# Turning the rows of the routed blocks and of a layer-norm by DMA in a mixer, MoE and attention kernel

### Which function is being tuned?

```python
x = L0_attn_a_x                                   # (16, 256, 128) float32
x = x + attn_a(_layernorm(x), W_q, W_k, W_v)      # a gated mixer
x = x + ffn(_layernorm(x), gate_w, gate_b, ...)   # the layer-norm and the routed blocks of the first stage
x = x + attn_b(_layernorm(x), qkv_w, ...)         # 16 heads of 8
x = x + ffn(_layernorm(x), gate_w, gate_b, ...)   # the routed blocks of the second stage, same weights

def _mlp(x, w1, b1, w2, b2):
    h = jax.nn.gelu(jnp.einsum('bsd,di->bsi', x, w1) + b1)      # d = 128, i = 512
    return jnp.einsum('bsi,id->bsd', h, w2) + b2

def ffn(x, ...):
    router_probs = softmax(einsum('bsd,de->bse', x, gate_w) + gate_b)   # 8 experts
    expert_values, expert_indices = top_k(router_probs, k=2)            # then normed to sum 1
    # weighted sum of the two chosen experts' _mlp, plus one shared _mlp of every row
    return x + _mlp(x, shared) + moe_out
```

### Which lines change?

Every block's rows are turned by `dma_start_transpose` on SyncE's queue: in the first stage from the gathered buffer to `xg` (two transfers per block), in the second directly from memory to `xg` (one per block, with a small transfer for the rows' other fields). The same is done once per group of eight tiles in the layer-norm. TensorE's turnings and the copies out of PSUM go. SyncE's loops over blocks are unrolled. In the diff, `hlc` is a dense view of the normed rows.

```diff
+        def gathered_rows(n, u):
+            return xg_laid[u], 16 * BT * (n // 4 + 1)
+        def loaded_rows(n, u):
+            return xg_laid[u], 16 * BT * len(range(u, NBLK, 4)) + 16 * (n // 4 + 1)
+        def turned_rows(u):
+            return xg[:, u, :].rearrange("p (h r) -> p h r", h=2)
...
                 for g in range(NG):
                     sp.wait_ge(l.lo, g + 1)
-                    sp.dma_start(group(rows, g), group(hl, g)[:, :, 0:2 * D]).then_inc(m.rows_out, 16)
+                    sp.dma_start_transpose(group(xT, g).rearrange("p t (h r) -> p (t h) r", h=2),
+                                           group(hlc, g).rearrange("p t n -> p (t n)")).then_inc(x_in[g], 16)
+                    sp.dma_start(group(rows, g), group(hlc, g)).then_inc(m.rows_out, 16)
...
-                with sp.Fori(0, LOOPED) as i:
-                    for u in range(4):
-                        store(4 * i + u, u)
-                for u in range(REST):
-                    store(4 * LOOPED + u, u)
+                def lay(n, u, i):
+                    if n >= 4:
+                        sp.wait_ge(m.up, m.ahead + n - 3)
+                    sp.wait_ge(m.rows[u], 16 * BT * (i + 1))
+                    for t in range(BT):
+                        sp.dma_start_transpose(turned_rows(u)[:, :, t * P:(t + 1) * P], grow[:, BT * u + t, :])\
+                            .then_inc(xg_laid[u], 16)
+                for u in range(4):
+                    lay(u, u, 0)
+                for n in range(NBLK):
+                    if n + 4 < NBLK:
+                        lay(n + 4, n % 4, n // 4 + 1)
+                    store(n, n % 4)
...
                 def fetch(n, v, row):
-                    if not (isinstance(n, int) and n < 4):
-                        sp.wait_ge(moe[1].turn, n - 3)
+                    if n >= 4:
+                        sp.wait_ge(moe[1].up, moe[1].ahead + n - 3)
                         sp.wait_ge(Post.didx, n - 3)
-                    sp.dma_start(erow[:, v, :, :], block_rows(row)).then_inc(Post.load[v], 16)
+                    sp.dma_start_transpose(turned_rows(v), region_dram[ds(row, BR), 0:2 * D]).then_inc(xg_laid[v], 16)
+                    sp.dma_start(erow[:, v, :, 2 * D:RW], block_rows(row)[:, :, 2 * D:RW]).then_inc(Post.load[v], 16)
...
                 def fetch_rows(f):
                     if f >= 4:
-                        pool.wait_ge(m.turn, f - 3)
+                        pool.wait_ge(*gathered_rows(f - 4, f % 4))
...
                 for b in range(NBATCH):
-                    pe.wait_ge(*copied(b))
-                    if b + GB < NBATCH:
-                        turn(b + GB, b % GB, b // GB + 1)
+                    if b % GB == 0:
+                        pe.wait_ge(x_in[b // GB], 2 * 16)
                     last = logits(b)
...
-                def turn(n, u, i):
...
-                            last = pe.transpose(TB[u % 2][:, o:o + P],
-                                                grow[:, BT * u + t, f] if r == 0 else erow[:, u, t, f], ident16[:, :])
-                    last.then_inc(m.turn, 1)
                 def up_routed(n, u, e):
-                    pe.wait_ge(m.xg, n + 1)
+                    pe.wait_ge(*(gathered_rows if r == 0 else loaded_rows)(n, u))
                     up(m.ahead + n, u, e, xg[:, u, 0:BR], xg[:, u, BR:2 * BR])
...
-                def copy_out(n, u):
-                    act.wait_ge(m.turn, n + 1)
-                    act.activation(xg[:, u, :], TB[u % 2][:, 0:2 * BR], ACT.Copy).then_inc(m.xg, 1)
```

More of the change, by code:

```diff
@@ L203, in build @@
             :, T * E:T * E + NBLK * E].rearrange("p (n e) -> p n e", n=NBLK)
+        hlc = hl[:, :, :].rearrange("p t n -> p (t n)")[:, 0:T * 2 * D].rearrange("p (t n) -> p t n", t=T)
         hl_dest = hl[:, :, :].rearrange("p t n -> p (t n)").bitcast(I32).rearrange(
@@ L303, in build @@
             xT = sem("ln_xT")
-            xTv = sem("ln_xTv")
             added = sem("ln_added")
@@ L383, in __init__ @@
                 self.y = sem(f"m{r}_y")
-                self.turn = sem(f"m{r}_turn")
-                self.xg = sem(f"m{r}_xg")
                 self.y_out = [sem(f"m{r}_y_out{u}") for u in range(4)]
@@ L388, in __init__ @@
                 self.last = sem(f"m{r}_last")
[L390 to L396, removed]
         def qkv_bank(b, c):
@@ L417, in build @@
         moe = [Moe(r) for r in range(2)]
+        xg_laid = [sem(f"xg_laid{u}") for u in range(4)]
+        def gathered_rows(n, u):
[4 more added lines that the diff above has]
+            return xg[:, u, :].rearrange("p (h r) -> p h r", h=2)
         def landed(n):
@@ L647, in fetch @@
                 def fetch(n, v, row):
-                    if not (isinstance(n, int) and n < 4):
-                        sp.wait_ge(moe[1].turn, n - 3)
+                    if n >= 4:
+                        sp.wait_ge(moe[1].up, moe[1].ahead + n - 3)
                         sp.wait_ge(Post.didx, n - 3)
-                    sp.dma_start(erow[:, v, :, :], block_rows(row)).then_inc(Post.load[v], 16)
[L653 to L662, removed]
+                    sp.dma_start_transpose(turned_rows(v), region_dram[ds(row, BR), 0:2 * D]).then_inc(xg_laid[v], 16)
+                    sp.dma_start(erow[:, v, :, 2 * D:RW], block_rows(row)[:, :, 2 * D:RW]).then_inc(Post.load[v], 16)
+                for n in range(NBLK):
+                    if n % 4 == 0:
+                        rows = registers(brow_i, n, min(4, NBLK - n), E * ER)
+                    fetch(n, n % 4, rows[n % 4])
             def lay_high(b):
@@ L1025, in _, with norm_logits @@
             pe.wait_ge(const_made, 1)
[L1027 to L1037, removed]
+            def norm_logits():
                 def logits(b):
@@ L1048, in logits @@
                     return last
-                for b in range(GB):
-                    turn(b, b, 0)
                 for b in range(NBATCH):
-                    pe.wait_ge(*copied(b))
-                    if b + GB < NBATCH:
-                        turn(b + GB, b % GB, b // GB + 1)
+                    if b % GB == 0:
+                        pe.wait_ge(x_in[b // GB], 2 * 16)
                     last = logits(b)
@@ L1245, in inverse_beside_shared @@
                             mm(IDX, zero16[:, :], zero16[:, 0:NT], False, True).then_inc(m.index, 1)
-                        if n == m.ahead - 1:
-                            turn(0, 0, 0)
                         down_shared(n)
@@ L1290, in up_routed @@
                 def up_routed(n, u, e):
-                    pe.wait_ge(m.xg, n + 1)
+                    pe.wait_ge(*(gathered_rows if r == 0 else loaded_rows)(n, u))
                     up(m.ahead + n, u, e, xg[:, u, 0:BR], xg[:, u, BR:2 * BR])
-                if r == 1:
-                    turn(0, 0, 0)
-                turn(1, 1, 0)
                 pe.wait_ge(ewt_used, NE)
+                pe.wait_ge(*((m.tok, 1) if r == 0 else (Post.table, 1)))
                 es = list(experts(0, 4))
                 up_routed(0, 0, es[0])
-                turn(2, 2, 0)
                 up_routed(1, 1, es[1])
@@ L1304, in moe_blocks @@
                         up_routed(n + 2, (n + 2) % 4, es[(n + 2) % 8])
[L1305 to L1309, removed]
+                    if n + 3 < NBLK and (n + 3) % 4 == 0:
+                        at = (n + 3) % 8
+                        es[at:at + 4] = experts(n + 3, min(4, NBLK - n - 3))
                     down_routed(n, n % 4, es[n % 8])
@@ L1532, in _ @@
             pe.wait_ge(bias_rows, 2 * 16 * len(BIASES))
-            norm_turns()
+            norm_logits()
             moe_blocks(0)
@@ L1559, in hi @@
                         act.wait_ge(l.norm, g // 2 + 1)
[L1560 to L1565, removed]
+                    act.activation(group(hlc, g)[:, :, 0:D], group(xn, g), ACT.Copy, scale=XS).then_inc(l.hi, 1)
                 act.wait_ge(l.var, 2)
@@ L1572, in norm @@
                 scaled_rows(3)
[L1573 to L1578, removed]
+                hi(2)
+                hi(3)
             def mix():
@@ L1733, in moe_blocks @@
                     last_group_beside_shared()
-                copy_out(0, 0)
-                copy_out(1, 1)
+                act.wait_ge(*((m.tok, 1) if r == 0 else (Post.table, 1)))
                 es = experts(0, 4)
@@ L1738, in moe_blocks @@
                 for u in range(1, 4):
-                    copy_out(u + 1, (u + 1) % 4)
                     gelu_routed(u, u, es[u])
@@ L1748, in moe_blocks @@
                         n = 4 * i + u
-                        copy_out(n + 1, (u + 1) % 4)
                         gelu_routed(n, u, es[u])
@@ L1755, in moe_blocks @@
                     n = 4 * LOOPED + u
-                    if u + 1 < REST:
-                        copy_out(n + 1, u + 1)
                     gelu_routed(n, u, es[u])
@@ L1924, in lo @@
                     dve.wait_ge(l.hi, g + 1)
-                    h = group(hl, g)
+                    h = group(hlc, g)
```

(2 more changed lines are left out.)

### Where does the old version spend its time?

One profiled execution on the slowest core, in us unless ns is written; L12 is line 12 of the kernel. 1 busy time (PEld: TensorE's weight loads), 2 busy tenths in 40 slices (PEclk: granted clock), 3 DMA queues, 4 the chain that ended last, 5 costly groups with the idle time before them and its releaser, 6 DMA issues.

```text
span 835.5 us, 21820 instructions
## 1 busy us (share of the span) xinstructions
PE 693.8 (83%) x7519; PEld 481.6 (58%) x7519; DVE 554.9 (66%) x1220; ACT 502.8 (60%) x1244; POOL 474.6 (57%) x500
## 2 busy tenths in 40 slices
PE   6847796898899678789878998888869798888897
PEld 3526685888889522334334434333248687778787
DVE  5896965666674586669867988864234266667646
ACT  5758474656665325658757887765453376666641
POOL 4955626777751677660676460375664246667650
PEclk9985998999999856889998999975569899999999
DMA  6334001332341322222222221211112122222217
GB/s 199 102 51 146 1 17 48 83 82 77 85 73 50 90 82 56 74 65 77 59 70 72 65 59 59 60 58 42 47 48 85 50 57 74 74 75 83 66 46 277
DMA packets 75811, 62.35 MB, mean 75 GB/s; under 512 B 11060, under 2 KB 68060, under 8 KB 75721
## 3 DMA queue, kind: packets, MB, share of 16 engines
q1 hardware_dynamic: 66632, 43.10, 18.2%
q0 software_dynamic: 9088, 17.98, 7.9%
HBM read 35.14 MB, written 26.68 MB: 74 GB/s over the span
## 4 chain that ended last, share of the span: by engine, by line
PE 50%; DVE 17%; ACT 9%; issue 8%; another core or an unknown queue 7%; POOL 4%; DMA 3%; SPq 1%; DVEq 1%; POOLq 0%; ACTq 0%
PE ps L1022 23%; PE ps L1188 9%; PE ps L1434 6%; DVE mx L2526 4%; PE ps L1203 3%; POOL gy L867 2%; PE ps L1447 2%; ACT scratch L1801 2%; PE ps L1229 2%; ACT h L1674 2%; DMA gy<-rows 1%; DVE stats L1887 1%; DVE hhi L2277 1%; PE ps L1410 1%
## 5 line engine op out<-in xcount | busy, mean ns | idle before, releaser
L2526 DVE TENSOR_REDUCE mx<-ps 128x2 f32<-128x512 f32 x256 | 169.0, 684 | 59.1 <-PE ps L1022 42.9
L1674 ACT ACTIVATE h<-ps,b1T 128x256 f32<-128x256 f32 x440 | 171.6, 479 | 60.1 <-PE ps L1022 46.0
L1801 ACT ACTIVATE scratch<-ps 128x512 f32<-128x512 f32 x256 | 146.8, 599 | 72.5 <-PE ps L1022 52.7
L1022 PE MATMUL ps<-xg,w1s 128*128 128x256 f16 x936 | 117.8, 275 | 20.7 <-issue 15.9
L1022 PE MATMUL ps<-qkst 32*128 32x256 f16 x1024 | 107.8, 303 | 25.0 <-issue 11.5
L969 POOL DMA_INDIRECT ytok<-yst,didx x78 | 92.0, 1180 | 58.5 <-DVE yst L2339 39.1
L826 POOL DMA_INDIRECT scratch<-rows,tok_i x78 | 93.9, 1204 | 54.2 <-DVE tok_i L2309 20.8
L1188 PE MATMUL ps<-w2s,hhi 128*128 x1248 | 118.4, 219 | 4.7 <-issue 3.2
L1022 PEld LDWEIGHTS ps<-xg,w1s 128*128 x936 | 87.3, 99 | 37.7 <-issue 27.6
L1700 ACT ACTIVATE xg<-ps 128x512 f16<-128x512 f16 x78 | 46.5, 597 | 98.1 <-PE ps L1229 59.6
L2279 DVE SCALAR_TENSOR_TENSOR hlo<-h,hhi 128x1024 f16<-128x1024 f32 x78 | 95.6, 1225 | 2.7
(11 more groups left out here) (310 smaller groups left out, 1107.9 us busy)
## 6 DMA issues: line engine op xcount, KB each, us to landing
qkst<-qk SPq DMA_DIRECT2D x32, 256.0 KB
gy<-rows SPq DMA_DIRECT2D x39, 136.0 KB
ysorted<-yst SPq DMA_DIRECT2D x39, 128.0 KB
vx<-in_L_ffn_ew SPq DMA_DIRECT2D x16, 256.0 KB, 3.4
qk<-hhi SPq DMA_DIRECT2D x32, 128.0 KB
xres<-in_L_attn_a_x SPq DMA_DIRECT2D x4, 512.0 KB, 5.9
rows<-hl SPq DMA_DIRECT2D x4, 512.0 KB, 3.7
qk<-hhi SPq DMA_DIRECT2D x32, 64.0 KB
```

What stands on the lines that cost most here:

```text
L1022: return pe.matmul(o, a, b, start=start, stop=stop)
L1674: last = act.activation(h32[:, u % 2, f], HB[u % 2][:, f], ACT.Gelu_apprx_tanh, bias=b1T[:, ds(e * CH + c, 1)], scale=1.0 / PS)
L1801: act.activation(prb[:, (s // 4 * 4 + (s + 2) % 4) % 8, :], ps[:, s % 2, :], ACT.Exp, scale=HD ** -0.5 / (PS * PS))\
L2526: dve.tensor_reduce(mx[:, c, j:j + 2], ps[:, score_bank(b, s), :].rearrange("p (n k) -> p n k", n=2), AX_X, ALU.max).then_inc(Att.mx, 1)
```

### How long did it take before?

| | before |
|---|---|
| median of the timed runs | 841.54 us |
| the profiled execution's own time | 837.54 us |
| its span in the trace | 835.5 us |
| TensorE matmul busy | 693.8 us (83%) |
| VectorE busy | 554.9 us (66%) |
| ScalarE busy | 502.8 us (60%) |
| GpSimd busy | 474.6 us (57%) |
| chain that ended last | TensorE 50%, VectorE 17%, ScalarE 9%, issue 8% |
| mean DMA rate | 75 GB/s |

### What was expected?

The prediction took TensorE to set the pace in both routed stages, with GpSimd level and the next wall. Its sum was 841.5 - 8 + 23 + 4 + 2 = 862.5 us, forecast as 862 us, range 829 to 940.

### Did it help?

The edit cost 3.0% of the run time.

The changed kernel takes 865.22 us (median of 10 runs, 858.37 to 871.12) against 839.47 us before (median of 10 runs, 836.83 to 842.41): ratio 1.0303, 95% interval 1.0266 to 1.034. It is slower by about 26 us. The profiled execution took 866.97 us by its own time, 865.2 us by its span.

What follows compares the result with a forecast made beforehand.

Steps and rivals of the forecast that it cites:

- the price of a turning DMA: Routed stages, SyncE's queue: 512 packets add 1.2 us per block on 16 engines; counted as 0.3 us more per block, 23 us.
- The gain of 8 us from TensorE: Routed stages: removing 0.22 us of turning from 78 blocks saves at most 17.2 us; 8 us counted, GpSimd being level.
- The starts, 4 us for the two stages: Start of each routed stage: one more DMA latency, 4 us together.
- The layer-norm, 2 us: Layer-norm: 2 MB of turning joins 2 MB of stores in one queue, 14.8 us; the logits wait, 2 us more.
- The place behind the store: First stage: a block's turning is issued only after the store of five blocks before, leaving about 5 us to land.

### Why was the prediction right, and which of its steps were wrong?

**The outcome.** 862 us was forecast and 865.2 us measured, slower as forecast. The forecast rise was 21 us (from 841.5) and the measured one 26 us (from 839.5). That the sum came so close is in part luck, as its terms did not hold one by one: it gave each of the two routed stages 9.5 us, and the traces show 22.7 us more in the first, start included, and 0.3 us less in the second.

**Main cause.** In the first stage SyncE's issuing became the slowest step. Each block needs two turning DMAs of 1.2 us of issue each and a store of 0.58 us, 3.18 us per block where nothing makes SyncE wait, and TensorE's products take 2.65 us. That alone is not above the 3.2 us that a block took before; but SyncE is one queue, in which the turnings of later blocks also stand behind stores that wait for results, and it had 17% of the stage left for that. The stretch of routed blocks grew from 123.4 to 138.8 us. With one turning DMA of twice the size per block, the same bytes, the kernel took 855.7 instead of 865.2 us (ratio to the kernel before 1.0148 instead of 1.0303), and the stretch 129.4 us. With the first stage given back to TensorE it took 842.1 us, ratio 0.9997. So the whole loss lies in that stage, to within 0.4%; the late start told below is the other part of it.

**The step that failed: the price of a turning DMA.** The prediction reckoned 0.3 us more per block in both stages, 23 us; the only cost it worked out for a turning was that of its packets at 36.5 ns, 1.2 us on 16 engines. The first stage paid 15.4 us over 39 blocks, 0.4 us each; the second paid 1.2 us in all. The packets were cheap: in the first stage they took 18.8 ns each, 0.7 us per block on 16 engines, which is the difference to the kernel with that stage given back to TensorE. What cost was the issue, 1.2 us per turning whatever its size, 64 or 128 KB, and that was in no term of the sum. The second stage issues one turning of 128 KB and a small load per block, 1.6 us, and so kept its pace. The Trainium skill, "Advanced Engine Details and Errata", section on the X-bar transpose (TRN2), says that transpose DMAs are as fast as regular ones. For the transfer the runs show less: 228 bytes per packet in 18.8 ns, 12 GB/s per engine, against 647 bytes in 36.5 ns, 18 GB/s, of the queue before. For the issue they do not agree either: 1.19 us for 128 KB turned, mostly 0.36 to 0.58 us for the 128 KB store.

**The gain of 8 us from TensorE.** None was seen. The sentence behind it, a block of 2.88 us with nothing idle, was read from one block of the chain; in the whole first stage half of the blocks followed each other at 2.87 us or less, but the others at up to 4.7 us, 3.2 us on average, so other waits already set the pace. In the second stage TensorE lost its turning and the stretch stayed at 131.2 against 132.3 us.

**The starts, 4 us for the two stages.** Too small for the first stage, 7.3 us, and for another reason than one more DMA latency. GpSimd was no longer held back by TensorE's turning and issued 15 gathers in a row instead of 10. VectorE and ScalarE, waiting for products whose records end at 127.6 and 130.9 us, went on at 143.1 and 143.3 us, 3.2 and 3.4 us after the last of these gathers; the trace has TensorE's signals for these products at 143.0 and 143.1 us, so it is the signals that came late. Holding back the gathers of four blocks cut the run to 8, ended the wait at 132.2 us and took the kernel to 859.9 us with the turning DMAs unchanged. In eight kernels VectorE's wait ended 0.6 to 3.2 us after the run. That a shorter run of gathers ends the wait earlier is shown; by what path it holds TensorE's signals up is not. The second stage's start was no later.

**The layer-norm, 2 us.** The first gather came 2.9 us later, the right size. With the layer-norm given back to TensorE the trace shows 4.6 us of it back, but the time, 862.5 us, cannot be told from the changed kernel's.

**The place behind the store.** The prediction said that a turning is issued only after an earlier block's store, with about 5 us left. That showed most clearly once the issue was halved: on the chain SyncE then idled 2.6 us for a result, and the turning behind that store landed 4.2 us after its issue began. With the turning put ahead of that store the stage's stretch was 124.7 instead of 129.4 us in one trace each, but the kernel took 854.0 against 855.7 us, which is no difference.

**What stays open.** With single turnings, the earlier place and the held-back gathers together the kernel took 846.4 us, ratio 1.0066, still slower. In its trace a 10.2 us wait of ScalarE ends 1.8 us after a later run of 13 gathers, so a part of the stall had moved; no run isolates the rest.

### What carries over to other kernels?

Before moving work to DMA, add up the issue time of the queue that will carry it, per loop step, and compare it with the slowest engine; bytes and packets come second, and one turning of 128 KB took no more time to issue than one of 64 KB. When a wait is removed, ask whom it had also been holding back: here TensorE's turning paced GpSimd's gathers. And read the pace of a loop from its first to its last turn, not from its best stretch: work taken off a busy engine gave nothing where other waits already set the pace.

### What did the runs show of the hardware?

- Issuing a turning DMA from SyncE takes mostly 1.17 to 1.25 us for 64 KB (at most 2.33) and 1.19 us for 128 KB; for 512 KB in the layer-norm 2.60 to 4.13 us. A plain store of 128 KB is issued mostly in 0.36 to 0.58 us.
- The packets of the first stage's turnings, 228 bytes on average, took 18.8 ns each.
- A single turning of 128 KB on the chain landed 4.2 us after its issue began.
- At the start of the first stage, TensorE's signals to VectorE, ScalarE and SyncE come late while GpSimd issues indirect gathers without a pause (one every 1.26 us): in eight kernels VectorE goes on 0.6 to 3.2 us after the run, though the products it waits for are recorded as done up to 15 us before. With the run cut from 15 gathers to 8, VectorE went on at 132.2 instead of 143.1 us.
